# The sum of a layer norm over eight blocks: seven f32 adds on GpSimd and one matmul, in place of four adds and four matmuls

**Profiler page.** The page is one execution under the profiler, slowest core; times in us unless marked ns, Lnnn a source line. Parts: engine busy times, 40 slices in busy tenths (PEclk is TensorE's granted clock), DMA queues, the critical chain, the costliest instruction groups (busy, mean ns, idle before and its releaser), DMA issues.

```text
span 729.3 us, 11808 instructions; the slowest of 8 cores (721.1 to 729.3 us)
## 1 busy us (share of the span) xinstructions
PE 699.4 (96%) x3271; PEld 320.8 (44%) x3271; DVE 498.9 (68%) x493; ACT 440.4 (60%) x664; POOL 375.6 (51%) x380
## 2 busy tenths in 40 slices
PE   7976999999999999999999999999999999999993
PEld 2322444444444444444444444444444444444472
DVE  2222568677596867978986948587685848768467
ACT  0432464565646456585759597694859769485753
POOL 2553858677685877768680432516052251605232
PEclk9998999999999999999999999999999999999997
DMA  7996355547688688647223150604114060411123
GB/s 160 149 147 123 58 115 157 108 99 183 135 192 169 134 171 221 189 78 191 58 102 132 57 175 1 231 1 165 67 58 175 1 232 1 165 67 58 59 116 116
DMA packets 39951, 87.84 MB, mean 120 GB/s; under 512 B 3536, under 2 KB 5584, under 8 KB 38096
## 3 DMA queue, kind: packets, MB, share of 16 engines
q1 hardware_dynamic: 31152, 67.17, 30.0%
q0 software_dynamic: 8736, 19.93, 16.4%
HBM read 73.45 MB, written 33.55 MB: 147 GB/s over the span
## 4 chain that ended last, share of the span: by engine, by line
PE 89%; DMA 6%; DVE 1%; issue 1%; POOL 1%; ACT 1%; DVEq 0%; SPq 0%; ACTq 0%; POOLq 0%
PE b L777 43%; PE b L753 43%; DMA wgb<-wg 3%; DMA wvb<-wv 2%; DMA y1a<-xt 2%; PE psm L786 2%; PE b L811 1%; PE psq L788 0%; DVEq L94 0%; POOL z L319 0%; DVE r L678 0%; SPq L221 0%; ACT zq L414 0%; DVE r L668 0%; DVE acc L587 0%
## 5 line engine op out<-in xcount | busy, mean ns | idle before, releaser
L557 DVE TENSOR_TENSOR_SCAN z<-aa,carry,sg 128x512 f32<-128x512 f32 x64 | 89.3, 1395 | 60.2 <-POOL carry L312 40.7
L319 POOL TENSOR_TENSOR z<-z,xres 128x512 f32<-128x512 f32 x56 | 112.4, 2008 | 11.8 <-POOL carry L312 11.8
L753 PE MATMUL b<-xbf,wgb 128*128 128x512 bf16 x376 | 90.5, 384 | 10.2 <-DMA wgb<-wg 10.2
L777 PE MATMUL b<-kab,wob 128*128 128x512 bf16 x448 | 97.8, 379 | 0.0
L334 POOL TENSOR_TENSOR r<-r,y1a 128x512 f32<-128x512 f32 x32 | 37.1, 1182 | 110.9 <-DVE r L622 110.9
L753 PE MATMUL b<-xbf,wvb 128*128 128x512 bf16 x376 | 89.4, 381 | 2.8 <-DMA wvb<-wv 2.8
L753 PE MATMUL b<-xbf,wdb 128*128 128x512 bf16 x376 | 89.9, 382 | 0.2
L305 POOL TENSOR_SCALAR aa<-aa 128x512 f32<-128x512 f32 x64 | 44.3, 692 | 83.8 <-ACT aa L402 81.6
L435 ACT ACTIVATE rl<-b 128x512 f32<-128x512 f32 x64 | 37.9, 594 | 74.3 <-PE b L777 70.0
L402 ACT ACTIVATE aa<-b,bpk_s 128x512 f32<-128x512 f32 x64 | 44.0, 688 | 51.1 <-PE b L753 51.1
L545 DVE TENSOR_TENSOR sg<-sg,b 128x512 f32<-128x512 f32 x64 | 43.4, 678 | 41.4 <-ACT b L399 41.4
(11 more groups left out here) (105 smaller groups left out, 1169.5 us busy)
## 6 DMA issues: line engine op xcount, KB each, us to landing
y1d<-z SPq DMA_DIRECT2D x16, 1024.0 KB, 5.8
xres<-xt SPq DMA_DIRECT2D x56, 256.0 KB, 5.1
yt<-r SPq DMA_DIRECT2D x14, 1024.0 KB, 4.6
z<-y1d SPq DMA_DIRECT2D x32, 256.5 KB, 4.9
y1a<-y1d SPq DMA_DIRECT2D x24, 256.5 KB, 6.0
xbf<-xt POOLq DMA_DIRECT2D x10, 512.0 KB, 10.2
y1a<-xt SPq DMA_DIRECT2D x8, 256.0 KB, 10.8
wgb<-wg POOLq DMA_DIRECT2D x8, 256.0 KB, 13.6
```

The lines of the kernel that those rows point to most:

```text
L319: g.tensor_tensor(out=zb, in0=zb, in1=residual, op=ALU.add).then_inc(s_z, 1)
L557: v.tensor_tensor_scan(out=zcols(t, k, k + 1), data0=ring(aa, u, 2), data1=ring(sg, u, 2), initial=carry[:, k:k + 1], op0=ALU.mult, op1=AL ...
L753: mm = p.matmul(out=bank[b + gi][:, :], lhsT=wt(w, k, kc), rhs=blk(xin[t % 3], kc), start=(kc == 0), stop=(kc == NB - 1))
L777: mm = p.matmul(out=bank[gidx % 6][:, :], lhsT=wt(w, k, kc), rhs=blk(rhs, kc), start=(kc == 0), stop=(kc == NB - 1))
```

**Starting point.**

- median of 3 runs: 733.23 us (731.3 to 734.04)
- profiled execution: its time, its span on the slowest core: 730.88 us, 729.3 us
- TensorE (PE) busy: 699.4 us, 96%
- VectorE (DVE) busy: 498.9 us, 68%
- ScalarE (ACT) busy: 440.4 us, 60%
- GpSimd (POOL) busy: 375.6 us, 51%
- chain of waits, share of TensorE: 89%

**Task.**

```
g, v, d = x @ Wg + bg, x @ Wv + bv, x @ Wd + bd
a = 0.001 + 0.998 * sigmoid(d)
h = linear_scan(sigmoid(g) * tanh(v), a)        # h[s] = a[s]*h[s-1] + x_scan[s]
x = layernorm(x + h)
xr, xk = mu_r*x + (1-mu_r)*x_prev, mu_k*x + (1-mu_k)*x_prev
x = layernorm(x + sigmoid(xr @ Wr.T) * (square(relu(xk @ Wk.T)) @ Wv.T))
layernorm(x) = (x - mean(x)) / sqrt(var(x) + 1e-5)
```

**Change tried.** Before, GpSimd adds block k and block 4+k into four bf16 tiles, and TensorE adds up the four in PSUM with four matmuls. After, GpSimd goes on in f32: four adds of pairs, two adds of those in between, and a last one that writes one bf16 tile, `total` (the first half of the tile `var`); TensorE does one matmul. For a norm of layer one the seven steps stand in GpSimd's slots 8t+5 to 8t+10, two of them in slot 8t+9; for a norm of layer two in two slots. A step waits for the one before it on the same engine.

```diff
-    free = STAT_AT[t - 1] + 1 if t else 0
     for k in range(4):
-        SUM_AT.setdefault(max(free, UIDX[(t, 4 + k)] + 1), []).append((t, k))
         SQ_AT.setdefault(squares[k], []).append((t, k))
         if t < LAST:
-            SUM_AT.setdefault(NU + 8 * t + 8, []).append((T + t, k))
             SQ_AT.setdefault(NU + 8 * t + (7, 8, 9, 9)[k], []).append((T + t, k))
+    for i in range(7):
+        SUM_AT.setdefault(UIDX[(t, NB - 1)] + (-2, -1, 0, 1, 2, 2, 3)[i], []).append((t, i))
+        if t < LAST:
+            SUM_AT.setdefault(NU + 8 * t + (8, 8, 8, 8, 9, 9, 9)[i], []).append((T + t, i))
...
+        part = zs[:, :].bitcast(F32)
+        total = var[:, :].bitcast(BF16)[:, 0:N]
...
+                if k >= 2:
+                    g.wait_ge(s_part, 2 * q + k - 1)
+                elif q >= 1:
+                    g.wait_ge(s_total, q)
+                g.tensor_tensor(out=blk(part, min(k, 1)), in0=zcols(q, k, k + 1), in1=zcols(q, 4 + k, 5 + k),
+                                op=ALU.add).then_inc(s_zs, 1)
+
+            def part_sum(q, k):
+                g.wait_ge(s_zs, 4 * q + k + 1)
+                if k == 2:
+                    g.wait_ge(s_part, 2 * q + 1)
+                g.tensor_tensor(out=blk(part, 0), in0=blk(part, 0), in1=blk(part, 1),
+                                op=ALU.add).then_inc(s_part, 1)
+
+            def total_sum(q):
+                g.wait_ge(s_zs, 4 * q + 4)
+                g.wait_ge(s_part, 2 * q + 2)
                 if q >= 1:
-                    g.wait_ge(s_stat, q)
-                g.tensor_tensor(out=blk(zs, k), in0=zcols(q, k, k + 1), in1=zcols(q, 4 + k, 5 + k),
-                                op=ALU.add).then_inc(s_zs, 1)
+                    g.wait_ge(s_rs, q)
+                g.tensor_tensor(out=total, in0=blk(part, 0), in1=blk(part, 1), op=ALU.add).then_inc(s_total, 1)
+
+            def sum_step(q, i):
+                if i == 6:
+                    total_sum(q)
+                elif i in (2, 4):
+                    part_sum(q, i // 2)
+                else:
+                    pair_sum(q, (0, 1, None, 2, None, 3)[i])
...
-                for q, k in SUM_AT.get(s, ()):
-                    pair_sum(q, k)
+                for q, i in SUM_AT.get(s, ()):
+                    sum_step(q, i)
...
-                for k in range(4):
-                    p.wait_ge(s_zs, 4 * q + k + 1)
-                    p.matmul(out=psm[:, :], lhsT=ones[:, :], rhs=blk(zs, k), start=(k == 0), stop=(k == 3))
+                p.wait_ge(s_total, q + 1)
+                p.matmul(out=psm[:, :], lhsT=ones[:, :], rhs=total, start=True, stop=True)
                 p.wait_ge(s_zqs, q + 1)
                 p.matmul(out=psq[:, :], lhsT=ones[:, :], rhs=zqs[:, :], start=True, stop=True).then_inc(s_stat, 1)
```

More of the change, by code:

```diff
@@ L158, in build_nc @@
         s_end_sub, s_end_app, s_end_out = sem("end_sub"), sem("end_app"), sem("end_out")
+        s_part, s_total = sem("part_sum"), sem("total_sum")
         s_omu, s_zero = sem("omu"), sem("y1_zero")
```

**Effect.** Change in run time: +5.9%.

| | before | after |
|---|---|---|
| median | 732.47 us | 775.68 us |
| span of the profiled execution, slowest core | 729.3 us | 774.0 us |
| GpSimd busy | 375.6 us | 452.0 us |
| matmuls of TensorE | 3,271 | 3,226 |
| mean granted clock of TensorE, median of die 0 | 0.987 | 0.965 |

The change makes the kernel slower: the ratio of the times is 1.0586, 95% interval 1.0567 to 1.0605, or some 43 us. The forecast was 754 us.

What follows compares the result with a forecast made beforehand. TensorE was taken to bound the kernel where the change acts. Waits of 33 us less 9.7 us of saved matmuls gave +23 us, taken as +21 us because other engines catch up: 754 us, range 743 to 766 us.

Steps and rivals of the forecast that it cites:

- The saving: In the 15 norms touched, three of four mean matmuls of 0.215 us go, saving 9.7 us if the total is ready.
- The mechanism: First layer: the total comes late in GpSimd's in-order stream, TensorE stands in seven norms; the last norm is spared.
- The waits: Seven first-layer norms wait 4.7 us in the mean, 33 us together; 3.4 us at 223.64 us, 6.1 us at 351.20 us.
- GpSimd has no idle time there: In the first-layer stretches before the total, GpSimd shows no idle time that could take up the adds, 4.4 us.
- give 2 us back: While TensorE stands, other engines catch up a little, so the loss is taken as +21 us instead of +23 us.
- the forecast's +21 us: Net over the kernel: 33 us of waits less 9.7 us saved is +23 us, taken as +21 us for catching up.
- The way to the other side: GpSimd catches up in slots ahead of each norm, totals are in time, 9.7 us kept, 723.5 us; chance of faster 0.07.

**Why the prediction was wrong.**

The main cause of the slowdown: in seven norms of the first layer TensorE's matmul of the mean waits for a total that GpSimd writes too late, 39.4 us in all, and TensorE then runs at a lower clock for a while, another 14.9 us; only 9.7 us are saved. With the same adds in the same places, but nobody waiting for the last of them, the kernel took 738.2 us against 730.73 us before, where the change took 775.1 us against 732.47 us.

**The saving was right.** The forecast gave 0.215 us for each of the 45 matmuls that go, 9.7 us. In the second layer, where GpSimd has time, the mean fell from 0.86 to 0.22 us a norm with no wait. The last norm that the change touches is the exception: there a wait for the sum of squares grew from 0.79 to 1.94 us, which takes that norm's share back.

**The mechanism was right.** The forecast said that in the first layer the total, at the end of GpSimd's in-order stream, would come after TensorE had reached the mean, that TensorE would stand, and that the last norm of that layer would be spared. The trace shows just these seven waits and none at the eighth. With three of the seven adds left out and the total in the same slot, the waits fell from 39.4 to 13.0 us and the time to 740.75 us. So of 5.6 us a norm, 3.8 us, (39.4 - 13.0) / 7, go with the three added adds, and 1.9 us are left with the place of the total. The adds don't do it alone: with all seven kept and the total two slots earlier, no norm waited for it.

**The waits were sized too small.** The forecast put three adds of 1.27 us on top of the end of a residual add, which made one norm 3.4 us late, another 6.1 us, 4.7 us in the mean and 33 us in all; measured were 4.74 and 6.68 us at these two, 5.6 us in the mean and 39.4 us in all. It also said that GpSimd has no idle time there to take the adds up; at the second of the two norms the trace of before has 1.56 us of waiting for ScalarE. The added steps took 1.46 to 1.57 us in the mean over the run and the residual adds ahead of them 2.06 us, because many fall beside an instruction of VectorE. The timeline of the kernel after, GpSimd and VectorE at one norm:

```profile
236.19 2.23 DVE L615 TENSOR_TENSOR acc<-acc,zq 128x1024 f32<-128x1024 f32 x1
237.30 2.24 POOL L341 TENSOR_TENSOR zs<-zs 128x512 f32<-128x512 f32 x1
...
244.55 0.66 DVE L573 TENSOR_TENSOR sg<-sg,b 128x512 f32<-128x512 f32 x1
...
245.66 1.26 POOL L349 TENSOR_TENSOR var<-zs 128x512 bf16<-128x512 f32 x1
```

The add that began while VectorE added two tiles in SBUF took 2.24 us, the one that began with VectorE idle took 1.26 us. Of 115 adds of this size on GpSimd in the first layer, the 86 that overlap a VectorE instruction with two inputs in SBUF took 2.19 us in the median, the other 29 took 1.27 us. The Trainium skill, page "SBUF — State Buffer", section "Who interferes with whom", says that a VectorE instruction with two SBUF inputs contends with a GpSimd instruction that reads SBUF; these rows agree.

**A term was missing: the clock.** The forecast let a standing TensorE give 2 us back, since the other engines catch up meanwhile, and gave the standing no price of its own. No run shows the gain, and the price is there. Behind each of the seven waits the granted clock over the next 9.4 to 10.3 us was 0.69 to 0.85, where it was 1.00 before, and matmuls stood 0.43 us apart in place of 0.22 us, the level of 1.2 GHz in place of 2.4 GHz. That is 14.9 us. When 22 matmuls of no use filled most of each wait, the clock stayed at 1.00 there and the kernel took 761.33 us, 13.8 us less, though the total came no sooner. This term and the undersized waits are the whole miss: 14.9 + (39.4 - 33) + 2 = 23.3 us, which with the forecast's +21 us make 44.3 us, and the spans of the two profiled executions differ by 44.7 us. The Trainium skill, page "TensorE: Matmul & The Clock Gate", section "Part 1: The HAM clock gate (the "warmup" mystery)", has these two levels and gives starts 426.7 and 215.7 ns apart for 512 columns; the trace agrees.

**The way to the other side, that the totals come in time and 9.7 us are kept, was not reached even by moving the steps up.** With two steps in each of three slots, the total two slots earlier than in the change, the mean waited for nothing, but the matmul behind it waited for the sum of squares, up to 2.7 us a norm, and the kernel took 742.17 us against 730.9 us before in the same session. With the four steps ahead of the total moved up and the total left in its late slot it took 775.5 us, as the change itself: the moved steps still stand ahead of the total in the same stream, and can gain only idle time. The forecast saw GpSimd as a list in series, and that accounts for most of this; but GpSimd is also one part of a loop. A residual add releases ScalarE's square, the square stands ahead of ScalarE's evacuations of PSUM, and an evacuation releases GpSimd's next scaling. In the run with the four steps moved up, the square waited 3.50 us for a delayed residual add, and the next scaling 0.91 us for the evacuation behind it.

**What to carry to other kernels.**

When work moves from the engine that bounds the kernel to one that is half idle over the whole run, look at the idle time of that engine between the last input and the moment when the result is needed, not at its share of the span: here 51% busy left no room for 4 us at the end of a norm. Count a wait of TensorE of several microseconds twice, once as the wait and once as the stretch of lower clock behind it; here 39.4 us of waits brought 14.9 us more. Moving steps up in an in-order stream gains only the idle time that they fill, as long as the result that is waited for stays behind them. What helped here was to move that result itself ahead of other work (775.1 to 742.17 us), and the work that it passed came late in its turn (742.17 against 730.9 us before).

**What the runs showed of the hardware that was not expected.**

- The clock falls for waits of a few microseconds inside a kernel that before was 96% busy on TensorE, and the length of the wait alone doesn't decide it. With three adds left out, it was 0.83 and 0.72 over the 10 us behind waits of 2.88 and 3.59 us on the slowest core, and 1.00 behind those of 0.92 and 1.40 us. But the waits of 3.6 us at that last norm were followed by 0.71 to 0.85 on seven cores and by 1.00 on the eighth, and with all steps moved up the waits of 2.05 us at the third norm were followed by 0.83 on three cores and by 1.00 on five. Behind all 56 waits for the total in the change, 3.9 to 6.9 us on eight cores, the clock fell.
- Matmuls whose result nobody uses made the kernel faster: 22 in each of seven norms took 13.8 us off the changed kernel, since they only took up time in which TensorE stood.
